# Channel mixing of a depthwise-convolution kernel: five chunks at a time on the whole array in place of chunk by chunk in four column groups

## Chip, cores and metric

The kernel runs on the 8 NeuronCores of one Trainium2 chip. Each core works on 16 of the 128 images and shares nothing with the others. The metric is the device time of the slowest core, in microseconds (us). TensorE is called PE, VectorE DVE, ScalarE ACT, GpSimd POOL, and SyncE SP, as in the profile; PEld is PE's loading of weights.

## What is computed

```python
yc  = _dwconv(xc, cen_tensor)                          # 32 channels, 3x3
yh  = _dwconv(xh, dir_tensor[:, None, :])              # 24 channels, 5 taps in a row
yv  = _dwconv(xv, dir_tensor[:, :, None])              # 24, 5 taps in a column
yd1 = _dwconv(xd1, dir_tensor[:, :, None] * eye)       # 24, 5 taps on a diagonal
yd2 = _dwconv(xd2, dir_tensor[:, :, None] * eye[:, ::-1])
out_cen = mix(cen2cen, yc) + mix(par2cen, yh + yv) + mix(dia2cen, yd1 + yd2)
od_cen  = mix(cen2dir, yc)
out_dirs = [od_cen + mix(dir2dir, t) for t in (yh, yv, yd1, yd2)]
...
x = x + _L0_conv_ref(_gn(x), ...)     # _gn: group norm, 32 groups of 4 channels
```

The input is 128 images of 128 channels and 48 x 48 pixels in f32. Each is normalised, goes through depthwise convolutions, is mixed across its channels by one 128 x 128 matrix (the `mix` calls together), and is added to the input.

## The kernel before

A core's 16 images are cut into 5 chunks each: four of 10 rows (480 pixels) and one of 8 rows (384). Chunks are numbered through, t = 0 to 79, so that chunk t belongs to image t // 5. All engines run programs that are written out by hand, and they meet at semaphores; an engine carries out its own program strictly in its written order.

For each chunk the work goes through these steps:

- ACT normalises the chunk into f32 (`normalised_chunk`, L420) and into an f16 high part (`high_part`, L426), POOL makes the f16 low part (`low_part`, L371). ACT does this 11 chunks ahead of the convolution.
- DMAs issued by SP and POOL copy high, high and low part of an image into `stacked`, where a channel has its copies in neighbouring partitions.
- PE convolves (`conv`, L718): 9 taps x 4 column groups, 36 matmuls. Column group j takes a 128 x 32 weight matrix and writes 32 partitions of `y_ps`, and the four groups of a tap run beside each other. `y_ps` has 4 buffers (`YR`), so `conv(t)` waits for `y_lo` of chunk t - 4.
- ACT turns `y_ps` into the f16 high part of y (`y_hi`, L442), DVE makes the low part (`y_lo`, L599). Both go to `y_sb`, which has 6 buffers (`YS`).
- PE mixes the channels (`mix`, L731): three products (high weights with high y, low with high, high with low), each in 4 column groups, 12 matmuls, into `out_ps`. `out_ps` has 3 buffers (`OR`): `mix(t)` waits until the residual of chunk t - 3 has been added (`added`).
- DVE adds the residual (`add_residual`, L606), which reads `out_ps` and adds into the image in SBUF; SP stores the image in two halves.

Statistics of later images run beside this: DVE's `stats_piece` (L508, `bn_stats`) and a chain of small DVE, PE (L742, L750) and ACT (L447) operations per image.

What is done when is set by tables at the top and by `mixed_by(t)`, the number of chunks that PE has mixed once it is through with step t. PE's step t is `conv(t)`, then the mixes from `mixed_by(t - 1)` up to `mixed_by(t)`. ACT's step t is `y_hi(t)`, then the normalising of chunk t + 11. DVE's step t is the residuals of the chunks from `mixed_by(t - 2)` to `mixed_by(t - 1)`, then statistics, and at its end `y_lo(t)`:

```python
for t in range(T):                                                # DVE
    chain(t, 0)
    for i in range(mixed_by(t - 2), mixed_by(t - 1)):
        add_residual(i)
    chain(t, 1)
    ...
    if t > 0:
        y_lo(t)
    chain(t, 3)
```

Before the change `mixed_by(t)` is t - 2 (at least 0), so that every step mixes one chunk and adds one residual. Below, "step +2" stands for the steps 7, 12, 17, ..., the third of an image, and +3, +4, +0, +1 for the ones after it.

Of the kernel before, what the change touches and what calls it, by code (L numbers as in the profile page):

```python
# [36 lines left out]
HW = 48  # L37
# [9 lines left out]
ROWS = [10, 10, 10, 10, 8]  # L47
NCH = len(ROWS)
# [21 lines left out]
XR = 8  # L70
NR, ER = 2, 3
YR, OR = 4, 3
YS = 6
Y_SCALE = 16.0

MIX_LAG, STORE_LAG = 3, 5
# [30 lines left out]
def build(nc, x_in, tables_in, out):  # L107
    B = x_in.shape[0]
    T = B * NCH
# [4 lines left out]
    with ctx:  # L114
        def sb(name, shape, dt):
            return ctx.enter_context(nc.sbuf_tensor(name, shape, dt))

        def ps(name, shape, dt):
            return ctx.enter_context(nc.psum_tensor(name, shape, dt))

        def sem(name):
            return ctx.enter_context(nc.semaphore(name))
# [4 lines left out]
        xn_piece = sb("xn_piece", [P, XN, CHUNK], F32)  # L127
        y_sb = sb("y_sb", [P, YS, 2, CHUNK], F16)

# [14 lines left out]
        mix_w16 = sb("mix_w16", [P, 2, P], F16)  # L144
# [12 lines left out]
        out_ps = ps("out_ps", [P, OR, 512], F32)  # L157
# [34 lines left out]
        y_lo_made = sem("y_lo_made")  # L192
        mixed = sem("mixed")
        added = sem("added")
# [16 lines left out]
        def wait(eng, s, count):  # L211
            if count > 0:
                eng.wait_ge(s, count)
# [34 lines left out]
        def across(ap, n):  # L248

            return bass.AP(tensor=ap.tensor, offset=ap.offset, ap=list(ap.ap) + [[0, n]])  # L250

        def mixed_by(t):
            return min(T, max(0, t + 1 - MIX_LAG))

        def stack_copy(eng, m, copy, part, done):

# [152 lines left out]
        def _(act):  # L409
# [28 lines left out]
            def y_hi(t):  # L438
                n = ROWS[t % NCH] * HW
                wait(act, mixed, t + 1 - YS)  # L440
                act.wait_ge(y_made, t + 1)
                nc.scalar.activation(y_sb[:, t % YS, 0, 0:n], y_ps[:, t % YR, 0:n], ACT.Identity,  # L442
                                     scale=y_scale[:, 0:1]).then_inc(y_hi_made, 1)
# [47 lines left out]
        def _(dve):  # L491
# [104 lines left out]
            def y_lo(t):  # L596
                n = ROWS[t % NCH] * HW
                dve.wait_ge(y_hi_made, t + 1)
                nc.vector.scalar_tensor_tensor(y_sb[:, t % YS, 1, 0:n], y_ps[:, t % YR, 0:n], y_scale[:, 0:1],  # L599
                                               y_sb[:, t % YS, 0, 0:n], ALU.mult, ALU.subtract).then_inc(y_lo_made, 1)  # L600

# [92 lines left out]
            for t in range(mixed_by(T - 2), T):  # L694
                add_residual(t)

        @block.tensor
        def _(pe):
            def conv(t):
# [21 lines left out]
                            start=(k == 0), stop=(k == PASSES - 1))  # L721
                mm.then_inc(y_made, 1)

            def mix(t):
                n = ROWS[t % NCH] * HW
                wait(pe, added, t + 1 - OR)
                pe.wait_ge(y_lo_made, t + 1)
                for k, (w, y) in enumerate(((0, 0), (1, 0), (0, 1))):
                    for j in range(TILES):
                        own = slice(WIDE * j, WIDE * (j + 1))  # L730
                        mm = nc.tensor.matmul(out_ps[own, t % OR, 0:n], mix_w16[:, w, own], y_sb[:, t % YS, y, 0:n],  # L731
                                              start=(k == 0), stop=(k == 2))
                mm.then_inc(mixed, 1)
# [42 lines left out]
            for t in range(T):  # L776
                conv(t)

                if t == MIX_LAG:
                    pe.wait_ge(mix_made, 1)  # L780
                for i in range(mixed_by(t - 1), mixed_by(t)):
                    mix(i)
            for t in range(mixed_by(T - 1), T):
                mix(t)

# [65 lines left out]
```

## Time and profile before

| what | value |
|---|---|
| median of 3 runs | 242.04 us (241.37 to 242.62) |
| the profiled execution | 241.9 us |
| its span, slowest core (core 5) | 240.0 us |
| spans of the 8 cores | 232.5 to 240.0 us |
| granted PE clock, means of the cores | 0.986 to 1.000 |
| PE busy | 206.3 us (86%), 4130 matmuls and as many weight loads |
| DVE, ACT, POOL busy | 175.8 (73%), 160.6 (67%), 140.1 us (58%) |

All rows below are of core 5. Its execution takes 1.9 us more than its span, before the first and after the last instruction. A row of the timeline gives the start in us from the span's beginning, the time from the first start to the last end of its instructions, the engine, the line, what is written and read, and how many instructions. Matmuls overlap each other, so the time that a group of them costs is read from its start to the start of the next group and not from its length.

### The profile page before, as it was taken

The page shows a single profiled execution, that of the slowest core. Times are in us where ns is not written, and L with a number is a line of the kernel's source. Part 1 is how long each engine was busy: PE and PEld are TensorE (multiplying, and loading weights), DVE is VectorE, ACT ScalarE, POOL GpSimd, SP SyncE. Part 2 cuts the span into 40 slices and gives each one's busy share as a digit, 9 for nine tenths or more (in the row PEclk, how much of TensorE's full clock was granted, in tenths as well). Part 3 has the DMA queues.
Part 4 walks back from the last instruction along what each step waited for, and adds up shares of the span by engine and source line. Part 5 has one row for each costly group of instructions (what it writes and reads, how often), then busy time and mean ns, then how long its engine had stood idle before and what let it go on. Part 6 is the DMA issues. An engine that isn't in the chain of part 4 may idle for free.

```text
span 240.0 us, 9683 instructions; the slowest of 8 cores (232.5 to 240.0 us)
## 1 busy us (share of the span) xinstructions
PE 206.3 (86%) x4130; PEld 164.3 (68%) x4130; DVE 175.8 (73%) x407; ACT 160.6 (67%) x253; POOL 140.1 (58%) x177
## 2 busy tenths in 40 slices
PE   0198869859895999999799897969799999999993
PEld 0055556438593797778668594957669899978991
DVE  4589998874974888978859595876859794545454
ACT  8171977969484887878768685866958888832320
POOL 9465797787633667576655838375573949460000
PEclk9999999999999999999999999999999999999999
DMA  7998994999799599999998998989796857687135
GB/s 150 291 329 274 337 323 155 310 331 342 263 285 350 223 333 357 333 360 322 341 326 295 341 306 318 299 305 329 264 302 236 288 221 275 238 294 286 59 146 197
DMA packets 21930, 68.03 MB, mean 283 GB/s; under 512 B 6016, under 2 KB 7936, under 8 KB 21888
## 3 DMA queue, kind: packets, MB, share of 16 engines
q1 hardware_dynamic: 15168, 54.50, 66.7%
q0 software_dynamic: 6720, 12.91, 16.3%
q8 instruction: 33, 0.54, 0.9%
q14 instruction: 9, 0.07, 0.1%
HBM read 19.05 MB, written 18.87 MB: 158 GB/s over the span
## 4 chain that ended last, share of the span: by engine, by line
PE 74%; DVE 12%; issue 7%; DMA 3%; ACT 2%; SPq 1%; DVEq 0%; ACTq 0%
PE y_ps L718 55%; PE out_ps L731 18%; DVE piece_stats L508 4%; DMA images<-x 3%; DVE y_sb L599 1%; DVE split L591 1%; DVE images L606 1%; ACT split L426 1%; PE stat_ps L742 1%; DVE chan_stats L512 1%; ACT xn_piece L420 1%; SPq L304 1%; ACT y_sb L442 0%; DVE mix_w L643 0%; PE stat_ps L750 0%
## 5 line engine op out<-in xcount | busy, mean ns | idle before, releaser
L718 PE MATMUL y_ps<-stacked,conv_w 128*32 128x480 f16 (+1 forms) x2880 | 175.9, 361 | 11.0 <-issue 10.9
L718 PEld LDWEIGHTS y_ps<-stacked,conv_w 128*32 128x32 f16 x2880 | 122.3, 96 | 35.9 <-issue 15.0
L371 POOL TENSOR_TENSOR split<-xn_piece,split 128x480 f16<-128x480 f32 (+1 forms) x75 | 77.1, 1034 | 62.9 <-ACT split L426 60.9
L442 ACT ACTIVATE y_sb<-y_ps,y_scale 128x480 f16<-128x480 f32 (+1 forms) x80 | 51.5, 643 | 55.3 <-PE y_ps L718 55.3
L599 DVE SCALAR_TENSOR_TENSOR y_sb<-y_ps,y_scale,y_sb 128x480 f16<-128x480 f32 (+1 forms) x80 | 55.4, 692 | 41.7 <-ACT y_sb L442 40.9
L731 PE MATMUL out_ps<-y_sb,mix_w 128*32 128x480 f16 (+1 forms) x960 | 77.4, 358 | 3.4 <-issue 3.2
L426 ACT ACTIVATE split<-images,norm_bias,norm_scale 128x480 f16<-128x480 f32 (+1 forms) x80 | 60.1, 761 | 2.5 <-DVE norm_bias L550 2.5
L420 ACT ACTIVATE xn_piece<-images,norm_bias,norm_scale 128x480 f32<-128x480 f32 (+1 forms) x71 | 53.9, 760 | 2.2 <-DMA stacked<-split 2.2
L508 DVE BATCH_NORM_STATS2 piece_stats<-images 128x6 f32<-128x480 f32 (+1 forms) x80 | 49.3, 630 | 8.0 <-DMA images<-x 8.0
L731 PEld LDWEIGHTS out_ps<-y_sb,mix_w 128*32 128x32 f16 x960 | 46.7, 96 | 11.9 <-issue 4.1
L606 DVE SCALAR_TENSOR_TENSOR images<-out_ps,images 128x480 f32<-128x480 f32 (+1 forms) x80 | 49.9, 627 | 2.2 <-PE out_ps L731 2.2
L265 POOL DMA_DIRECT2D stacked<-split x84 | 45.7, 546 | 2.5 <-issue 0.4
L742 PE MATMUL stat_ps<-chan_stats,tables 128*32 128x1 f32 x128 | 5.6, 173 | 14.5 <-DVE chan_stats L512 14.5
L742 PEld LDWEIGHTS stat_ps<-chan_stats,tables 128*32 128x32 f32 x128 | 5.8, 111 | 16.9 <-issue 10.7
L447 ACT ACTIVATE std<-stat_ps,eps 128x1 f32<-128x1 f32 x16 | 4.0, 250 | 8.8 <-PE stat_ps L750 8.8
L758 PE MATMUL out_ps<-stacked 128*96 128x480 f16 x34 | 9.6, 455 | 0.0
L522 DVE SCALAR_TENSOR_TENSOR spread<-mean_gap,chan_stats 128x1 f32<-128x1 f32 x16 | 9.1, 566 | 0.1
L350 POOL MEMSET stacked<- 128x5212 uint32 (+1 forms) x2 | 7.7, 3898 | 0.3 <-POOLq L841 0.3
L758 PEld LDWEIGHTS out_ps<-stacked 128*96 128x96 f16 x34 | 5.1, 154 | 4.0 <-issue 2.4
L750 PEld LDWEIGHTS stat_ps<-spread,tables 128*32 128x32 f32 x128 | 5.5, 111 | 2.9 <-DVE spread L522 2.4
L750 PE MATMUL stat_ps<-spread,tables 128*32 128x1 f32 x128 | 5.8, 173 | 1.3 <-DVE spread L522 1.3
L528 DVE RECIPROCAL newton<-std 128x1 f32<-128x1 f32 x16 | 2.6, 163 | 5.2 <-ACT std L447 5.1
(40 smaller groups left out, 47.8 us busy)
## 6 DMA issues: line engine op xcount, KB each, us to landing
stacked<-split SPq DMA_DIRECT2D x42, 299.8 KB, 4.0
stacked<-split POOLq DMA_DIRECT2D x84, 149.9 KB, 4.8
images<-x SPq DMA_DIRECT2D x15, 720.0 KB, 9.5
out<-images SPq DMA_DIRECT2D x15, 720.0 KB, 7.6
images<-x SPq DMA_DIRECT2D x16, 432.0 KB, 8.4
out<-images SPq DMA_DIRECT2D x15, 432.0 KB, 7.2
stacked<-split SPq DMA_DIRECT2D x6, 375.0 KB, 4.7
stacked<-split SPq DMA_DIRECT2D x6, 224.5 KB, 3.9
```

What stands on the lines that cost most here:

```text
L265: eng.dma_start(stacked[SLOTS * a + copy:SLOTS * (b - 1) + copy + 1:SLOTS, e, :, BASE:BASE + SPAN], split[SLOTS * a:SLOTS * b, n, copy // ...
L371: nc.gpsimd.tensor_tensor(rows(split[:, m % NR, 1, :], at, ROWS[c]), xn(t).rearrange("p (r w) -> p r w", w=HW), rows(split[:, m % NR, 0, : ...
L420: return nc.scalar.activation(xn(t), pixels(images[:, m % XR, :], c), ACT.Identity, bias=norm_bias[:, m % 4:m % 4 + 1], scale=norm_scale[: ...
L426: nc.scalar.activation(rows(split[:, m % NR, 0, :], ROW0[c] * PITCH, ROWS[c]), px.rearrange("p (r w) -> p r w", w=HW), ACT.Identity, bias= ...
L442: nc.scalar.activation(y_sb[:, t % YS, 0, 0:n], y_ps[:, t % YR, 0:n], ACT.Identity, scale=y_scale[:, 0:1]).then_inc(y_hi_made, 1)
L508: nc.vector.bn_stats(piece_stats[:, m % 2, c, :], pixels(images[:, s, :], c)).then_inc(stats_made, 1)
L599: nc.vector.scalar_tensor_tensor(y_sb[:, t % YS, 1, 0:n], y_ps[:, t % YR, 0:n], y_scale[:, 0:1], y_sb[:, t % YS, 0, 0:n], ALU.mult, ALU.su ...
L606: nc.vector.scalar_tensor_tensor(px, out_ps[:, t % OR, 0:ROWS[c] * HW], 1.0 / Y_SCALE, px, ALU.mult, ALU.add).then_inc(added, 1)
L718: mm = nc.tensor.matmul(y_ps[WIDE * j:WIDE * (j + 1), t % YR, 0:ROWS[c] * HW], conv_w16[:, j, k, :], rows(stacked[:, m % ER, j, :], BASE + ...
L731: mm = nc.tensor.matmul(out_ps[own, t % OR, 0:n], mix_w16[:, w, own], y_sb[:, t % YS, y, 0:n], start=(k == 0), stop=(k == 2))
L742: mm = nc.tensor.matmul(stat_ps[own, 2 * (m % 2):2 * (m % 2) + 1], group_mean[:, own], chan_stats[:, m % 2, 0:1], start=True, stop=True)
L758: nc.tensor.matmul(out_ps[0:96, 0, 0:TILES * 120], stacked[:, ER - 1, 0, 0:96], stacked[:, ER - 1, :, 0:120], start=True, stop=True)
```

## The change

```diff
-YS = 6
+YS = 9
...
         def mixed_by(t):
-            return min(T, max(0, t + 1 - MIX_LAG))
+            return max(0, t + 1 - MIX_LAG) // NCH * NCH if t + 1 - MIX_LAG < T - NCH else min(T, t + 1 - MIX_LAG)
...
+            def mix_image(m):
+                for t in range(NCH * m, NCH * (m + 1)):
+                    n = ROWS[t % NCH] * HW
+                    wait(pe, added, t + 1 - OR)
+                    pe.wait_ge(y_lo_made, t + 1)
+                    for k, (w, y) in enumerate(((0, 0), (0, 1), (1, 0))):
+                        mm = nc.tensor.matmul(out_ps[:, t % OR, 0:n], mix_w16[:, w, :], y_sb[:, t % YS, y, 0:n],
+                                              start=(k == 0), stop=(k == 2))
+                    mm.then_inc(mixed, 1)
...
-                for i in range(mixed_by(t - 1), mixed_by(t)):
-                    mix(i)
+                if mixed_by(t) - mixed_by(t - 1) == NCH:
+                    mix_image(mixed_by(t - 1) // NCH)
+                else:
+                    for i in range(mixed_by(t - 1), mixed_by(t)):
+                        mix(i)
```

`mixed_by` now stands still for five steps and then goes up by five, in step +2. There PE calls `mix_image`: the five chunks of the image before, one behind another, each by three matmuls of 128 x 128 weights where it had 12 of 128 x 32. Images 0 to 14 are mixed so, at the steps 7, 12, ..., 77; the last image is mixed chunk by chunk with the old `mix` and the old lag. `y_sb` grows to 9 buffers, because y of a chunk now waits up to eight steps for its mix.

PE's order, one image from the middle of step +2 on, before (names: `y_ps` is written by `conv`, `out_ps` by the mixes, `stat_ps` by the statistics):

```order
L718 MATMUL y_ps<-stacked,conv_w 32x480 x16
L742 MATMUL stat_ps<-chan_stats,tables 32x1 x4
L718 MATMUL y_ps<-stacked,conv_w 32x480 x20
L731 MATMUL out_ps<-y_sb,mix_w 32x384 x12
L718 MATMUL y_ps<-stacked,conv_w 32x480 x16
L750 MATMUL stat_ps<-spread,tables 32x1 x4
L718 MATMUL y_ps<-stacked,conv_w 32x480 x20
L731 MATMUL out_ps<-y_sb,mix_w 32x480 x12
L718 MATMUL y_ps<-stacked,conv_w 32x384 x36
L731 MATMUL out_ps<-y_sb,mix_w 32x480 x12
L718 MATMUL y_ps<-stacked,conv_w 32x480 x36
```

and the same stretch of the change, where the first row holds the steps +0 and +1 and the first 16 matmuls of step +2:

```order
L719 MATMUL y_ps<-stacked,conv_w 32x480 x88
L753 MATMUL stat_ps<-chan_stats,tables 32x1 x4
L719 MATMUL y_ps<-stacked,conv_w 32x480 x20
L731 MATMUL out_ps<-y_sb,mix_w 128x480 x12
L731 MATMUL out_ps<-y_sb,mix_w 128x384 x3
L719 MATMUL y_ps<-stacked,conv_w 32x480 x16
L761 MATMUL stat_ps<-spread,tables 32x1 x4
L719 MATMUL y_ps<-stacked,conv_w 32x480 x20
L719 MATMUL y_ps<-stacked,conv_w 32x384 x36
```

The mixes have left the gaps between the convolutions and stand together behind the convolution of step +2. DVE's order around the same place, from the statistics of step +2 on, before:

```order
L517 TENSOR_TENSOR mean_gap<-chan_stats,stat_ps 128x1 [waits group_mean_made]
L508 BN_STATS piece_stats<-images 128x6 [waits loaded6_0]
L522 SCALAR_TENSOR_TENSOR spread<-mean_gap,chan_stats 128x1 [waits gap_made]
L599 SCALAR_TENSOR_TENSOR y_sb<-y_ps,y_scale,y_sb 128x480 [waits y_hi_made]
L606 SCALAR_TENSOR_TENSOR images<-out_ps,images 128x384 [waits mixed]
L528 RECIPROCAL newton<-std 128x1 [waits std_made]
```

and with the change:

```order
L518 TENSOR_TENSOR mean_gap<-chan_stats,stat_ps 128x1 [waits group_mean_made]
L509 BN_STATS piece_stats<-images 128x6 [waits loaded6_0]
L523 SCALAR_TENSOR_TENSOR spread<-mean_gap,chan_stats 128x1 [waits gap_made]
L600 SCALAR_TENSOR_TENSOR y_sb<-y_ps,y_scale,y_sb 128x480 [waits y_hi_made]
L607 SCALAR_TENSOR_TENSOR images<-out_ps,images 128x480 [waits mixed] x4
L607 SCALAR_TENSOR_TENSOR images<-out_ps,images 128x384 [waits mixed]
L529 RECIPROCAL newton<-std 128x1 [waits std_made]
```

All five residuals of an image now stand behind the `y_lo` of step +2, that is behind the low part of the chunk whose convolution PE has finished just ahead of the five mixes.

## Rows read from the trace of the kernel before

**Rows 1.** The page's chain of work that ended last, shares of the span by line.

```profile
PE y_ps L718 55%; PE out_ps L731 18%; DVE piece_stats L508 4%; DMA images<-x 3%; DVE y_sb L599 1%; DVE split L591 1%; DVE images L606 1%; ACT split L426 1%; PE stat_ps L742 1%; DVE chan_stats L512 1%; ACT xn_piece L420 1%; SPq L304 1%; ACT y_sb L442 0%; DVE mix_w L643 0%; PE stat_ps L750 0%
```

**Rows 2.** Timeline of PE, steps +1 to +3 of an image.

```profile
121.74 2.06 PE L718 MATMUL y_ps<-stacked,conv_w 128*32 128x480 f16 x36
123.58 0.83 PE L731 MATMUL out_ps<-y_sb,mix_w 128*32 128x480 f16 x12
124.19 1.05 PE L718 MATMUL y_ps<-stacked,conv_w 128*32 128x480 f16 x16
...
126.09 0.74 PE L731 MATMUL out_ps<-y_sb,mix_w 128*32 128x384 f16 x12
126.58 1.09 PE L718 MATMUL y_ps<-stacked,conv_w 128*32 128x480 f16 x16
```

**Rows 3.** Timeline of PE, a convolution of 384 pixels and the mix behind it.

```profile
63.50 1.69 PE L718 MATMUL y_ps<-stacked,conv_w 128*32 128x384 f16 x36
64.98 0.82 PE L731 MATMUL out_ps<-y_sb,mix_w 128*32 128x480 f16 x12
```

**Rows 4.** Timeline of DVE, steps +2 and +3; brackets: idle before, and its releaser.

```profile
125.23 0.65 DVE L606 SCALAR_TENSOR_TENSOR images<-out_ps,images 128x480 f32<-128x480 f32 x1
...
127.13 0.72 DVE L599 SCALAR_TENSOR_TENSOR y_sb<-y_ps,y_scale,y_sb 128x480 f16<-128x480 f32 x1
127.77 0.55 DVE L606 SCALAR_TENSOR_TENSOR images<-out_ps,images 128x384 f32<-128x384 f32 x1
```

**Rows 5.** Timeline of ACT: steps +3 and +4, and the start of a step +2.

```profile
102.47 0.66 ACT L442 ACTIVATE y_sb<-y_ps,y_scale 128x480 f16<-128x480 f32 x1 [0.26 <-PE y_ps L718]
103.03 0.70 ACT L420 ACTIVATE xn_piece<-images,norm_bias,norm_scale 128x384 f32<-128x384 f32 x1
103.63 0.70 ACT L426 ACTIVATE split<-images,norm_bias,norm_scale 128x384 f16<-128x384 f32 x1
104.58 0.58 ACT L442 ACTIVATE y_sb<-y_ps,y_scale 128x384 f16<-128x384 f32 x1 [0.26 <-PE y_ps L718]
105.06 0.77 ACT L420 ACTIVATE xn_piece<-images,norm_bias,norm_scale 128x480 f32<-128x480 f32 x1
105.74 0.77 ACT L426 ACTIVATE split<-images,norm_bias,norm_scale 128x480 f16<-128x480 f32 x1
...
126.44 0.66 ACT L442 ACTIVATE y_sb<-y_ps,y_scale 128x480 f16<-128x480 f32 x1 [0.52 <-PE y_ps L718]
```

**Rows 6.** Warm-up matmuls over the array (96 of 128 columns): line view, timeline of PEld.

```profile
L758 PEld LDWEIGHTS out_ps<-stacked x34: 122/122/203, 11.9 to 20.9; 128*96 128x96 f16 x34
L758 PE MATMUL out_ps<-stacked x34: 364/364/632, 11.9 to 21.1; 128*96 128x480 f16 x34
...
16.69 4.31 PEld L758 LDWEIGHTS out_ps<-stacked 128*96 128x96 f16 x21 [0.20 <-issue]
```

**Rows 7.** Chain in order of time: from DVE's statistics to PE's start on them.

```profile
43.13 0.04 issue
43.17 0.24 PE stat_ps L742 x8
```

**Rows 8.** Waits of PE on core 5 (total us, times, longest), and of core 3.

```profile
PE y_ps L718 <- issue: 10.9, 7, 2.6
PE out_ps L731 <- issue: 3.2, 2, 1.9
...
PE y_ps L718 <- issue: 4.5, 4, 2.6
```

**Rows 9.** Chain in order of time: two of PE's waits for nothing that the profile shows.

```profile
118.13 1.76 issue
...
131.81 1.07 issue
```

**Rows 10.** Timeline of ACT and PE at steps 7 and 8, the first image.

```profile
44.58 0.66 ACT L442 ACTIVATE y_sb<-y_ps,y_scale 128x480 f16<-128x480 f32 x1
...
44.78 1.02 PE L718 MATMUL y_ps<-stacked,conv_w 128*32 128x480 f16 x16
```

## The prediction

> **What bounds the kernel now.** I read the chain that ended last first: 55% of the span is the convolution's matmuls and 18% the mixes [rows 1]. So PE's own stream is the limit, and the question is what the change does to that stream.
>
> PE's timeline gives the prices. A convolution of 480 pixels costs 1.84 us (121.74 to 123.58), one with statistics inside 1.90 (124.19 to 126.09), a mix of 480 pixels 0.61 (123.58 to 124.19) and of 384 pixels 0.49 (126.09 to 126.58) [rows 2]; a convolution of 384 pixels costs 1.48 [rows 3]. The reader is to see that a mix's 12 matmuls take the time of three: 0.61 / 3 = 0.203 us for each product, since the four column groups run beside each other. The same rate comes out of the convolution, 1.84 / 9 = 0.204.
>
> The third view is the waits of PE: 14.1 us (10.9 + 3.2) in which it waits for nothing that the profile shows, inside runs of matmuls whose neighbours need the same data [rows 8]. Two of them lie 13.7 us apart [rows 9], about one image of PE's instructions: (36 + 12) x 2 x 5 + 32 for statistics = 512. I take them for a late supply of instructions. That is an inference; core 3 has only 4.5 us of it in its convolutions [rows 8].
>
> **The change part by part.**
>
> *Three wide matmuls for twelve narrow ones: 0 us.* The whole array's nearest row is the warm-up, 96 columns wide and 480 long: 21 weight loads in 4.31 us, 0.205 us each, with the loads of 0.12 us beside the matmuls [rows 6]. That is the pace of a column quadruple. So the five mixes of an image cost 4 x 0.61 + 0.49 = 2.93 us either way.
>
> *Going from column groups to the whole array and back.* No row shows it without some other wait in front. A single matmul lasts 0.36 us where the next starts 0.205 after it [rows 6], so the bounds are 0 and 0.36 us for each passage, and I take the difference, 0.16: the part of the last matmul that its successor would otherwise overlap. The passage in is hidden by the wait below, the one back is paid. The Trainium skill, "TensorEngine Tiling (Array Packing)", Key Properties, says that a change of tiling mode drains the engine, which speaks against this change; by that rule the passage would cost an estimated 0.16 us fifteen times, 2.4 us, and without it nothing.
>
> *The wait that the change adds.* This is the large term. `out_ps` has three buffers, so the fourth mix of an image waits for the first residual. Before, that residual was added steps earlier. Now DVE's order puts all five residuals behind `y_lo` of step +2, which needs `y_hi` from ACT, which needs the convolution that ends just where the mixes begin. Let s be the time at which PE can start the first mix (126.09 in [rows 2]). ACT starts `y_hi` at 126.44 = s + 0.35 [rows 5], DVE `y_lo` at 127.13 = s + 1.04, and the operation behind it at 127.77 = s + 1.68; a residual of 480 pixels lasts 0.65 [rows 4]. So the first residual is done at s + 2.33, and PE sees it 0.04 later [rows 7]. PE has done three mixes at s + 1.83. The wait is 2.37 - 1.83 = 0.54 us.
>
> *ACT is late by then.* Without mixes between them the convolutions of the steps +3, +4, +0, +1, +2 follow each other at 1.84, 1.48, 1.84, 1.84 and 1.90 us. ACT's steps cost 0.56 + 0.60 + 0.60 = 1.76 (+3), 0.48 + 0.68 + 0.68 = 1.84 (+4) and 0.56 + 0.68 + 0.68 = 1.92 (+0, +1) from start to start [rows 5]. Against the convolution that ends during each, ACT falls behind by 0.28, 0.00, 0.08 and 0.02, together 0.38 us; it makes this good during the next mixes. Bounds are 0 and 0.38 + 0.3 (should POOL's low parts hold ACT up); I take 0.38, and 0 for the last two mixed images, since ACT has normalised the last chunk by step 69. `y_ps` has four buffers, so the convolutions themselves don't wait for this.
>
> *The rest of the five mixes.* The fourth mix starts at s + 2.37 + 0.38 = s + 2.75, with its first weights not yet loaded (0.12, bounds 0 and 0.2 [rows 6]), and ends at s + 3.48. The second residual is done by s + 2.71 + 0.65 = s + 3.36, in time. The fifth mix ends at s + 3.97, the passage back at s + 4.13. Against 2.93 that is 1.20 us for an image, 0.82 without ACT's lag. Later residuals are on DVE alone, which then still waits for PE's statistics in step +3; stores start up to two steps later, and the eight image buffers cover that.
>
> *The first image* costs more, because before, its mixes lay in gaps of PE that exist anyway. `y_hi` of step 7 starts at 44.58, held by ACT's normalising and not by PE [rows 10]. So: `y_lo` at 45.27, the first residual from 45.91 to 46.56, the fourth mix from 46.60 to 47.33, the fifth to 47.82, back to convolving at 47.98. Before, step 8 began at 44.78 [rows 10]: 3.2 us lost.
>
> *The supply of instructions.* 75 chunks lose 9 matmuls and 9 loads each; an image has 422 PE instructions where it had 512, 18% fewer. Scaled so, the 14.1 us fall by 2.5. A fetch that falls into the mixes with their wait is hidden too: I add a quarter of that again, 0.6. Together -3.1; bounds 0 and -14.1, with core 3's 4.5 in between (-9.6).
>
> *The last image*, mixed as before, and nine buffers for y: 0. Nothing waits for y's buffers, since `y_hi` needs the mix of nine chunks before.
>
> Sum: 3.2 + 12 x 1.20 + 2 x 0.82 - 3.1 = +16.1 us. On the profiled execution's 241.9 (0.1 under the median shown) that is 258.0 us.
>
> **The rivals.**
>
> *A. The supply of instructions recovers* (the other side). PE's new waits give the fetch time, and all of its late arrivals go: -14.1. The place is the ten-odd stalls inside the convolutions. With the lowest prices above (no ACT lag, no passage, no load: 14 x 0.54 + 2.9 = 10.5 us) the sum is -3.6, 238 us. It decides as soon as more than 10.5 us of the 14.1 go. For it: the stalls differ much between cores [rows 8], so they are no fixed price. Against: all costs would have to be at their lower ends, and eight cores must all be lucky, as the slowest one counts.
>
> *B. Weight loads of the whole array are not hidden.* Then a mix costs 3 x 0.12 = 0.37 more. The first three end at s + 2.93 and not before the residual at 2.75; the last two pay six loads where one was counted: 0.18 + 0.61 = 0.79 more per image, 258.0 + 15 x 0.79 = 270 us. Against it stand the 21 loads at 0.205 us [rows 6]. The Trainium skill, "TensorE: Matmul & The Clock Gate", Part 3, What overlaps and what doesn't, states that a load overlaps running matmuls only where its row group differs, which in whole-array matmuls it never does; the warm-up at 0.205 us speaks against that here, so the rule gets a small chance.
>
> *C. The wait isn't there.* If the first residual came early enough, only 14 passages (2.2 us) and the first image would stay, whose five mixes from 44.29 (0.49 before 44.78) would end 2.6 us later than the one before, against -3.1: 1.7, 244 us. It would need DVE to reach the residual within 1.8 us of s, while `y_hi` and `y_lo` alone take 1.3 after a start at 0.35.
>
> **How the numbers follow.** Forecast 0.73; B 0.12; A 0.09; C 0.06. The forecast case reaches down to 247 us, with the wait's terms at their lowest (10.5) and the supply at -5, between -3.1 and core 3's -9.6; and up to 269, with ACT's lag 0.3, the passage 0.20 and the load 0.08 higher (14 x 0.58 = 8.1) and nothing gained in the supply (3.1). B lies at 270. The range is 247 to 270 us; A and C stay out. A measurement here can tell 0.5%, 1.2 us, from no change. Faster by more: A less what of it ends near the tipping point, 0.08. Within: that part of A and the lower part of C, 0.04. Slower: the forecast, B and the rest of C, 0.88.
>
> **What would show it.** Right: PE waits before the mixes for the residual (`images`, L606 before) once per image, about 0.9 us each, 13 us in all; a fourth mix starting some 2.8 us after the first, the convolution of step +3 about 4.1 us after it; wide matmuls 0.2 us apart. In that view a pace above 0.3 would be B; no such waits, C; idle "issue" time on PE near zero on every core, A. Wrong in a way not listed: ACT or POOL late enough that convolutions wait for `y_lo`.

## The result and the profile after

The changed kernel takes 259.75 us (median of 4 runs, 258.91 to 260.84) against 242.33 us before (4 runs, 241.37 to 243.02): a ratio of 1.0724, with 1.0668 to 1.0781 as its 95% interval. In some executions the cores of one die run longer at a lower clock, and all ratios here leave those executions out on both sides, while the medians hold every one. The forecast was 258.0 us. The total lies near it, but two of its terms were far off, in opposite directions.

The profiled execution took 260.84 us; its slowest core is now core 6, with a span of 259.0 us (the cores: 253.7 to 259.0, mean granted clocks 0.974 to 0.998). The chain of the page by line, in place of [rows 1]:

```profile
PE y_ps L719 20%; ACT y_sb L443 11%; ACT xn_piece L421 9%; DVE spread L523 8%; DVE y_sb L600 8%; PE out_ps L731 7%; DMA images<-x 7%; DVE piece_stats L509 6%; ACT split L427 5%; DVE images L607 5%; DVE split L592 1%; POOL stacked L266 1%; SPq L305 0%; DVE chan_stats L513 0%; DVE mix_w L644 0%
```

Where PE's own stream made the chain before, the chain now changes over between PE, ACT and DVE in every image. An operation on 128 x 1 values, `spread`, holds 8% of the span. The waits of PE on core 6 (us in total, times, longest), to be held against [rows 8]:

```profile
PE out_ps L731 <- DVE images L607: 20.6, 15, 2.9
PE stat_ps L753 <- DVE chan_stats L513: 17.3, 5, 10.8
...
PE stat_ps L753 <- issue: 0.3, 1, 0.3
```

The wait for the residual is there once per image as forecast, but it is 20.6 us and not 13. The waits for nothing that the profile shows are gone: 0.3 us here, at most 1.7 on any core, where core 5 had 10.9 + 3.2 before. PE's timeline on core 6 shows a burst of mixes:

```profile
131.72 2.00 PE L731 MATMUL out_ps<-y_sb,mix_w 128*128 128x480 f16 x9
135.25 1.27 PE L731 MATMUL out_ps<-y_sb,mix_w 128*128 128x480 f16 x6 [1.53 <-DVE images L607]
136.45 1.02 PE L719 MATMUL y_ps<-stacked,conv_w 128*32 128x480 f16 x16
```

Nine wide matmuls last 2.00 us, so the whole array runs at the pace of [rows 6]. The fourth mix starts 3.53 us after the first (135.25 - 131.72; forecast 2.75), and convolving goes on 1.20 us after that (136.45 - 135.25; forecast 1.38). The burst costs 4.73 us (136.45 - 131.72) where five mixes cost 2.93: 1.80 more, against 1.20 in the forecast.

DVE, ACT and POOL in the same burst, from their timelines on core 6; DVE's rows answer to [rows 4]:

```profile
132.09 1.91 DVE L523 SCALAR_TENSOR_TENSOR spread<-mean_gap,chan_stats 128x1 f32<-128x1 f32 x1
133.93 0.70 DVE L600 SCALAR_TENSOR_TENSOR y_sb<-y_ps,y_scale,y_sb 128x480 f16<-128x480 f32 x1
...
132.17 0.66 ACT L443 ACTIVATE y_sb<-y_ps,y_scale 128x480 f16<-128x480 f32 x1
...
127.43 3.42 POOL L266 DMA_DIRECT2D stacked<-split  x6
130.86 3.12 POOL L372 TENSOR_TENSOR split<-xn_piece,split 128x480 f16<-128x480 f32 x3
```

ACT's `y_hi` ends at 132.83 (132.17 + 0.66), so `y_lo` could start there. It starts at 133.93, because DVE is still in `spread`. `spread` needs 1.91 us for 128 numbers and ends at 134.00, with POOL's three low parts (130.86 + 3.12 = 133.98). It had started in the second of them, which runs from 131.89, and waited for the third as well. They stand back to back because POOL was busy with its six DMA issues for 3.42 us while ACT ran on. In the kernel before, too, `spread` (126.42 + 0.65 = 127.07) ended with a low part of POOL's (125.99 + 1.07 = 127.06), and it lasted 0.65 us; the first two rows below are of its timelines of POOL and DVE on core 5, and the line view (busy us and mean ns of one behind the first bar) gives `spread` a mean of 566 ns:

```profile
125.99 1.07 POOL L371 TENSOR_TENSOR split<-xn_piece,split 128x480 f16<-128x480 f32 x1 [1.40 <-ACT split L426]
...
126.42 0.65 DVE L522 SCALAR_TENSOR_TENSOR spread<-mean_gap,chan_stats 128x1 f32<-128x1 f32 x1
...
L522 DVE SCALAR_TENSOR_TENSOR spread<-mean_gap,chan_stats 128x1 f32<-128x1 f32 x16 | 9.1, 566 | 0.1
```

and the same line after the change:

```profile
L523 DVE SCALAR_TENSOR_TENSOR spread<-mean_gap,chan_stats 128x1 f32<-128x1 f32 x16 | 22.8, 1424 | 0.1
```

The Trainium skill, "SBUF — State Buffer", Who interferes with whom, says that a DVE instruction with two inputs in SBUF contends with a GpSimd instruction that reads SBUF, and that the ports which the two share are an exclusive lock. The trace agrees: `spread` reads `mean_gap` and `chan_stats`, and its end is POOL's end. It shows two things besides. DVE does not get in between POOL's second and third low part, but waits for both. And the residuals, the same kind of operation with one of their inputs in PSUM, are not held: the five of this burst take 2.80 us from 134.55, 0.56 each, while POOL makes its next low part from 134.26 to 135.33.

Nine of the fifteen bursts are like this one, with `spread` at 1.90 to 3.23 us. In the first three it lasts 0.81 to 0.88 us. There the wait has other reasons: in the second burst ACT is late (`y_hi` starts 2.01 us after the first mix, 60.32 against 58.31), and the third is told below.

Two other places in PE's timeline on core 6 matter. First the first image and one near the end, where ACT has nothing left to normalise:

```profile
47.74 1.02 PE L719 MATMUL y_ps<-stacked,conv_w 128*32 128x480 f16 x16
...
219.79 2.00 PE L731 MATMUL out_ps<-y_sb,mix_w 128*128 128x480 f16 x9
222.23 1.27 PE L731 MATMUL out_ps<-y_sb,mix_w 128*128 128x480 f16 x6 [0.45 <-DVE images L607]
223.43 2.89 PE L719 MATMUL y_ps<-stacked,conv_w 128*32 128x480 f16 x56
```

Step 8 starts at 47.74 where it started at 44.78 [rows 10]: 2.96 us lost, forecast 3.2. The burst at 219.79 costs 3.64 us, 0.71 over the 2.93; forecast 0.82. There are three such bursts, one more than I counted. Secondly, two longer waits with a lower clock behind them:

```profile
77.65 1.64 PE L731 MATMUL out_ps<-y_sb,mix_w 128*128 128x480 f16 x6 [2.59 <-DVE images L607]
...
164.57 2.34 PE L731 MATMUL out_ps<-y_sb,mix_w 128*128 128x480 f16 x6 [2.86 <-DVE images L607]
```

The view by windows of the same core (us; busy time and count of PE, PEld, DVE, ACT, POOL; granted PE clock; DMA share; GB/s):

```profile
77.65:81.00 3.35, 3.35 (x34) 1.35 (x38) 2.20 (x4) 0.00 (x0) 0.00 (x0) 0.61 0.46 168
81.00:84.00 3.00, 3.00 (x72) 1.72 (x64) 1.87 (x8) 1.60 (x4) 0.00 (x0) 0.86 0.99 204
164.50:167.00 2.50, 2.42 (x10) 0.87 (x14) 1.85 (x5) 0.00 (x0) 0.00 (x0) 0.50 0.22 91
167.00:171.00 4.00, 4.00 (x56) 1.71 (x52) 1.74 (x7) 0.44 (x2) 0.00 (x0) 0.55 0.98 293
```

After the waits of 2.59 and 2.86 us PE ran for some microseconds at or near the lower of its two levels (1.2 GHz), and six mixing matmuls took 1.64 and 2.34 us in place of 1.27. Worked out from the four rows, the clock costs 3.35 x 0.39 + 3.00 x 0.14 + 2.50 x 0.50 + 4.00 x 0.45 = 4.8 us of this core's span. What sets it off is not settled by this: after the wait of 2.34 us at 62.64 the granted clock stayed at 1.00. Nor is it the change's alone. Core 5, the slowest before, had next to none of it, but core 6 had two such stretches before the change too, worth 3.4 us by its mean granted clock of 0.986 over 239.7 us. One follows a wait of 2.28 us, and 36 matmuls of a convolution there take 3.68 us in place of 2.06:

```profile
52.46 3.68 PE L718 MATMUL y_ps<-stacked,conv_w 128*32 128x480 f16 x36 [2.28 <-issue]
```

The 2.86 us are `spread` again, which there lasts 3.23 us: it starts near the end of the first of four low parts (4.14 us together) and waits for the other three. Before the 2.59 us DVE stood 2.18 us behind the load of an image:

```profile
160.09 3.23 DVE L523 SCALAR_TENSOR_TENSOR spread<-mean_gap,chan_stats 128x1 f32<-128x1 f32 x1
...
159.16 4.14 POOL L372 TENSOR_TENSOR split<-xn_piece,split 128x480 f16<-128x480 f32 x4
...
74.98 0.66 DVE L509 BATCH_NORM_STATS2 piece_stats<-images 128x6 f32<-128x480 f32 x1 [2.18 <-DMA images<-x]
```

### The profile page after: what moved, and what is told of

It reads as the page before. It is cut to its first block, busy times and chain, and to the rows that moved or that the text cites. A ratio compares the mean times of both kernels' runs of the same rounds, so it can differ in the third digit from the quotient of the medians.

```text
span 259.0 us, 8330 instructions; the slowest of 8 cores (253.7 to 259.0 us)
## 1 busy us (share of the span) xinstructions
PE 215.4 (83%) x3455; PEld 141.4 (55%) x3455; DVE 190.6 (74%) x407; ACT 157.3 (61%) x253; POOL 139.3 (54%) x177
## 4 chain that ended last, share of the span: by engine, by line
DVE 31%; PE 28%; ACT 26%; DMA 7%; issue 5%; POOL 1%; SPq 1%; ACTq 0%; DVEq 0%; POOLq 0%
PE y_ps L719 20%; ACT y_sb L443 11%; ACT xn_piece L421 9%; DVE spread L523 8%; DVE y_sb L600 8%; PE out_ps L731 7%; DMA images<-x 7%; DVE piece_stats L509 6%; ACT split L427 5%; DVE images L607 5%; DVE split L592 1%; POOL stacked L266 1%; SPq L305 0%; DVE chan_stats L513 0%; DVE mix_w L644 0%
## 5 line engine op out<-in xcount | busy, mean ns | idle before, releaser
L719 PE MATMUL y_ps<-stacked,conv_w 128*32 128x480 f16 (+1 forms) x2880 | 153.2, 366 | 0.1
L719 PEld LDWEIGHTS y_ps<-stacked,conv_w 128*32 128x32 f16 x2880 | 110.9, 97 | 29.2 <-issue 8.4
L731 PE MATMUL out_ps<-y_sb,mix_w 128*128 128x480 f16 (+1 forms) x225 | 50.4, 367 | 20.6 <-DVE images L607 20.6
L731 PEld LDWEIGHTS out_ps<-y_sb,mix_w 128*128 128x128 f16 x225 | 19.3, 99 | 51.4 <-DVE images L607 31.3
L607 DVE SCALAR_TENSOR_TENSOR images<-out_ps,images 128x480 f32<-128x480 f32 (+1 forms) x80 | 45.2, 624 | 0.7 <-PE out_ps L731 0.6
L523 DVE SCALAR_TENSOR_TENSOR spread<-mean_gap,chan_stats 128x1 f32<-128x1 f32 x16 | 22.8, 1424 | 0.1
L753 PE MATMUL stat_ps<-chan_stats,tables 128*32 128x1 f32 x128 | 4.2, 181 | 17.7 <-DVE chan_stats L513 17.3
L753 PEld LDWEIGHTS stat_ps<-chan_stats,tables 128*32 128x32 f32 x128 | 2.8, 109 | 23.0 <-DVE chan_stats L513 11.7
L761 PEld LDWEIGHTS stat_ps<-spread,tables 128*32 128x32 f32 x128 | 4.3, 119 | 4.6 <-DVE spread L523 1.9
L358 POOL TENSOR_SCALAR images<-images,norm_scale,norm_bias 128x480 f32<-128x480 f32 x2 | 2.4, 1182 | 5.4 <-DVE norm_bias L551 5.4
```

Source lines behind the costliest of these rows:

```text
L523: nc.vector.scalar_tensor_tensor(spread[:, :], mean_gap[:, :], mean_gap[:, :], chan_stats[:, m % 2, 1:2], ALU.mult, ALU.add).then_inc(spre ...
L607: nc.vector.scalar_tensor_tensor(px, out_ps[:, t % OR, 0:ROWS[c] * HW], 1.0 / Y_SCALE, px, ALU.mult, ALU.add).then_inc(added, 1)
L719: mm = nc.tensor.matmul(y_ps[WIDE * j:WIDE * (j + 1), t % YR, 0:ROWS[c] * HW], conv_w16[:, j, k, :], rows(stacked[:, m % ER, j, :], BASE + ...
L731: mm = nc.tensor.matmul(out_ps[:, t % OR, 0:n], mix_w16[:, w, :], y_sb[:, t % YS, y, 0:n], start=(k == 0), stop=(k == 2))
```

## The experiments

Two questions were open. The first is what lengthens the burst: `spread` behind POOL, the order of DVE's work, or the whole array. The second is why the waits for nothing that the profile shows went away: fewer instructions on PE, the place at which they fall due, or the traffic of the DMAs. The times of before that the ratios refer to were taken on the same chip as the experiment.

**Changed kernel, `spread` with one tensor input.** `mean_gap` and `chan_stats` enter as scalars of a `tensor_scalar`, which reads one tensor.

```diff
-nc.vector.scalar_tensor_tensor(spread[:, :], mean_gap[:, :], mean_gap[:, :], chan_stats[:, m % 2, 1:2],
-                               ALU.mult, ALU.add)
+nc.vector.tensor_scalar(spread[:, :], mean_gap[:, :], mean_gap[:, :], chan_stats[:, m % 2, 1:2],
+                        ALU.mult, ALU.add)
```

> The changed kernel with one DVE instruction rewritten: the spread of step +2 (mean_gap squared plus the channel variance) is made by a tensor_scalar with one tensor input and two per-partition scalars, in place of a scalar_tensor_tensor with two tensor inputs from SBUF. Theory 1: the old form waits until POOL's running low parts are through (1.91 us where it took 0.65 before), and so holds y_lo, the first residual and the fourth mix. Then the instruction takes 0.15 to 0.25 us, the first mix of an image stands about 2.75 us ahead of the fourth in place of 3.53, twelve images gain 0.8 us each, the half-speed stretches of PE's clock behind waits above 2.5 us go too, and the time falls from 259.75 to 246 to 251 us. Rival: the spread is long for another reason (its semaphore, or small DVE instructions behind each other); then it stays near 1.9 us and the time stays at 258 to 261 us.

Measured: 247.36 us, ratio 1.0193 (1.0113 to 1.0272). Of PE's, DVE's and POOL's timelines on its slowest core:

```profile
129.46 2.00 PE L731 MATMUL out_ps<-y_sb,mix_w 128*128 128x480 f16 x9
131.93 1.27 PE L731 MATMUL out_ps<-y_sb,mix_w 128*128 128x480 f16 x6 [0.48 <-DVE images L607]
...
129.83 0.26 DVE L523 TENSOR_SCALAR spread<-mean_gap,chan_stats 128x1 f32<-128x1 f32 x1
130.59 0.72 DVE L600 SCALAR_TENSOR_TENSOR y_sb<-y_ps,y_scale,y_sb 128x480 f16<-128x480 f32 x1 [0.51 <-ACT y_sb L443]
...
128.59 3.11 POOL L372 TENSOR_TENSOR split<-xn_piece,split 128x480 f16<-128x480 f32 x3
```

`spread` is done in 0.26 us while the same three low parts run on POOL. `y_lo` now waits for ACT, and the fourth mix starts 2.47 us after the first in place of 3.53. One instruction form is worth 259.75 - 247.36 = 12.4 us of the 17.4 that the change costs. One part of the expectation missed: the stretches of low clock are still there (0.50 from 44 to 46 and from 64 to 66 us on this core, mean 0.984), though no wait for a residual is longer than 2.0 us.

**Changed kernel, the burst in four column groups.** The five mixes stay together, but each has its 12 narrow matmuls again.

```diff
-mm = nc.tensor.matmul(out_ps[:, t % OR, 0:n], mix_w16[:, w, :], y_sb[:, t % YS, y, 0:n], ...)
+for j in range(TILES):
+    own = slice(WIDE * j, WIDE * (j + 1))
+    mm = nc.tensor.matmul(out_ps[own, t % OR, 0:n], mix_w16[:, w, own], y_sb[:, t % YS, y, 0:n], ...)
```

> The changed kernel, whose five mixes in a row are made again by 12 matmuls of 128 x 32 weights in column groups in place of three of 128 x 128: the burst alone, an image has 512 PE instructions again. Theory 1: the loss is the wait for the first residual and does not depend on the width, and it was the smaller number of instructions that ended PE's unexplained waits; so these come back in part (4 to 10 us over the run, some hidden behind the wait for the residual) and the time is 262 to 270 us. Rival a: the waits for the residual give the supply of instructions its time, whatever their number; then no unexplained waits, and 258 to 261 us. Rival b: wide matmuls or the passages between modes cost something themselves; then this is faster than the change, below 257 us.

Measured: 257.95 us, ratio 1.0627 (1.0554 to 1.07). PE on its slowest core:

```profile
131.17 2.01 PE L733 MATMUL out_ps<-y_sb,mix_w 128*32 128x480 f16 x36
134.81 1.28 PE L733 MATMUL out_ps<-y_sb,mix_w 128*32 128x480 f16 x24 [1.64 <-DVE images L607]
135.92 1.01 PE L719 MATMUL y_ps<-stacked,conv_w 128*32 128x480 f16 x16
```

The burst costs 4.75 us (135.92 - 131.17), as with wide matmuls; from the fourth mix to the next convolution it is 1.11 in place of 1.20. The width of the matmuls is worth about 0.1 us per image. PE has its 512 instructions per image again, and still no wait for nothing that the profile shows is listed on any of the eight cores. That the waits fell with the number of instructions, as I had assumed in the forecast, doesn't hold.

**Kernel before, mixed chunk by chunk on the whole array.** The same exchange of narrow for wide, without the standing together.

```diff
-for j in range(TILES):
-    own = slice(WIDE * j, WIDE * (j + 1))
-    mm = nc.tensor.matmul(out_ps[own, t % OR, 0:n], mix_w16[:, w, own], y_sb[:, t % YS, y, 0:n], ...)
+mm = nc.tensor.matmul(out_ps[:, t % OR, 0:n], mix_w16[:, w, :], y_sb[:, t % YS, y, 0:n], ...)
```

> The kernel before, whose mixes are made by three matmuls of 128 x 128 weights each, but chunk by chunk as before, with six buffers for y: the wide matmuls alone, 422 PE instructions for an image, two passages between column groups and the whole array for each of 80 chunks. Theory 1: fewer instructions end most of PE's unexplained waits (14.1 us on the slowest core), and a passage costs between 0 and 0.16 us each way: with free passages 228 to 232 us, with 0.16 us for one of the two 241 to 244 us, for both 253 to 258 us. Rival: it is the waits of the burst that ended the unexplained ones; then these stay at 8 to 14 us, and the time is 242 us plus the passages.

Measured: 246.52 us, ratio 1.0148 (1.0082 to 1.0213). PE on core 1:

```profile
120.62 2.06 PE L718 MATMUL y_ps<-stacked,conv_w 128*32 128x480 f16 x36
122.61 0.78 PE L729 MATMUL out_ps<-y_sb,mix_w 128*128 128x480 f16 x3
123.32 2.06 PE L718 MATMUL y_ps<-stacked,conv_w 128*32 128x480 f16 x36
```

The convolution takes 1.99 us and the mix 0.71, where they took 1.84 and 0.61 [rows 2]: 0.25 us per chunk for going to the whole array and back. The Trainium skill, "TensorEngine Tiling (Array Packing)", Key Properties, says that a change of tiling mode drains the engine; this run agrees and gives it the 0.25 us. Over 80 chunks that would be 20 us. The kernel got only 1.5% slower; here too the unexplained waits are down, to between 0.8 and 2.3 us on each core.

**Changed kernel, two residuals ahead of `spread` and `y_lo`.** The first two residuals of a burst move into DVE's step +2.

```diff
+def early(t):
+    return 2 if mixed_by(t) - mixed_by(t - 1) == NCH else 0
...
-for i in range(mixed_by(t - 2), mixed_by(t - 1)):
+for i in range(mixed_by(t - 2) + early(t - 1), mixed_by(t - 1)):
     add_residual(i)
...
+for i in range(mixed_by(t - 1), mixed_by(t - 1) + early(t)):
+    add_residual(i)
 chain(t, 2)
```

> The changed kernel with the residuals of an image's first two chunks moved on DVE from behind y_lo of step +2 to ahead of the spread and of y_lo in the same step. Theory 1: the fourth and fifth mix then find their buffers free, PE's 20 us of waits for the residual fall under 2 us, an image takes 12.2 to 12.5 us in place of 14.0, and the time falls to 232 to 238 us, below the kernel before. Rival: DVE itself has become the limit around the burst (five residuals and the spread in one place), y_lo comes so late that convolutions of the steps +3 to +1 wait for it, and the time stays above 245 us.

Measured: 241.92 us, ratio 1.0048 (0.9989 to 1.0108). Waits and timeline of PE on its slowest core:

```profile
PE out_ps L736 <- DVE images L607: 2.7, 2, 2.1
PE y_ps L724 <- issue: 2.4, 3, 1.6
```
```profile
126.56 3.09 PE L736 MATMUL out_ps<-y_sb,mix_w 128*128 128x480 f16 x15
129.59 1.02 PE L724 MATMUL y_ps<-stacked,conv_w 128*32 128x480 f16 x16
...
141.88 1.02 PE L724 MATMUL y_ps<-stacked,conv_w 128*32 128x480 f16 x16
```

The 15 matmuls run through without a wait, the burst costs 3.03 us (129.59 - 126.56), and an image 12.29 (141.88 - 129.59). So the whole of the change's net loss hung on where the first residuals stand in DVE's order. The total that I expected was too low: I had put a gain on top of the kernel before, though its undisturbed images have no such wait either, and the time lost in the first image stays.

**Kernel before, `spread` with one tensor input** (the edit of the first experiment).

> The kernel before with the spread rewritten to one tensor input, and nothing else. Theory 1: there a single low part of POOL runs beside the spread, which lasts 0.65 us and ends before y_hi is done, so that y_lo does not wait for it: the same time as before within 0.5% (241 to 243.5 us), with a spread of 0.15 to 0.25 us. Rival: the spread has cost time before as well, or the new form is faster in itself; then over 1% less (below 240 us).

Measured: 241.1 us, ratio 0.9987 (0.9931 to 1.0044), no difference. `spread` takes 260 ns, in place of 566, but PE's few waits for it stay (1.3 to 4.3 us on the cores before, 2.2 to 3.8 now). The block by POOL is in both kernels; only in the changed one do `y_lo` and the residuals behind it hold PE up.

**Two residuals first, and the burst in column groups** (the edits of the second and the fourth experiment together).

> Two residuals first, with the five mixes made by 12 matmuls in column groups again: PE has no waits for residuals, and 512 PE instructions for an image. Theory 1: it is the number of instructions that decides on PE's unexplained waits; then these rise from 0.2 to 3.3 us on a core (two residuals first, wide) to 5 to 12 us, and the time from 241.9 to 245 to 250 us. Rival a: mixes that stand together end these waits whatever their number; then they stay under 3.5 us, and the time is 240 to 242 us, since the passages to the whole array and back fall away (0.1 us an image by the two bursts that ran). Rival b: both count; between.

Measured: 240.54 us, ratio 1.0001 (0.995 to 1.0053). PE on its slowest core, core 3, around one image:

```profile
141.37 1.10 PE L724 MATMUL y_ps<-stacked,conv_w 128*32 128x480 f16 x16
...
153.52 1.02 PE L724 MATMUL y_ps<-stacked,conv_w 128*32 128x480 f16 x16
```

An image takes 12.15 us (153.52 - 141.37). The unexplained waits are 1.1 to 5.7 us on the eight cores, with as many instructions per image as before the change, where they were 4.9 to 14.1. That lies between the 0.2 to 3.3 us of the wide version and the kernel before. So the number of instructions does not decide it alone even where PE has no long waits for residuals; that it has a smaller part is not excluded.

**Two residuals first, images 0 and 1 chunk by chunk,** to win back the first image; and the same with the one-input `spread`.

```diff
 def mixed_by(t):
-    return max(0, t + 1 - MIX_LAG) // NCH * NCH if t + 1 - MIX_LAG < T - NCH else min(T, t + 1 - MIX_LAG)
+    n = min(T, max(0, t + 1 - MIX_LAG))
+    return n // NCH * NCH if 2 * NCH <= n < T - NCH else n
```

> Two residuals first, and the images 0 and 1 mixed chunk by chunk in column groups as the last one is. Theory 1: the first burst stands in the start-up, where ACT and DVE hold PE and mixes chunk by chunk lie in gaps; so step 8 starts at 44.4 to 45.5 us again in place of 46.7 to 48.7, the second image gains little, and the time falls by 2 to 4 us to 238 to 240 us, 1% below the kernel before. Rival: the start-up is set by statistics and loads, and what PE gains there it waits for later; then the time stays within 1 us of 241.9.

> The same as the run with the first two images by chunk, and the spread with one tensor input. Theory 1: the spread comes behind two residuals here, when POOL's low parts are through or nearly so (0.21 and 0.28 us in two images looked at), so that there is next to nothing to gain: within 1 us of the run without it. Rival: in some images POOL is later, the spread is long there, and the waits of PE that are left (2 to 4 us a core) go: 1 to 3 us less, 236 to 238 us.

Measured: 242.57 us, ratio 1.0102 (1.0058 to 1.0145), and 242.65 us, ratio 1.0083 (1.0032 to 1.0133). The time won at the start (step 8 begins at 45.18 and 45.30 on the cores shown) is lost again in the first burst: PE on core 3 of the first and on core 2 of the second has one long wait for a residual. In the second, DVE stands 4.60 us behind the load of an image there, ahead of the two early residuals:

```profile
PE out_ps L737 <- DVE images L608: 3.4, 1, 3.4
```
```profile
PE out_ps L737 <- DVE images L608: 3.6, 1, 3.6
...
74.21 0.66 DVE L510 BATCH_NORM_STATS2 piece_stats<-images 128x6 f32<-128x480 f32 x1 [4.60 <-DMA images<-x]
```

The one-input `spread` adds nothing here, since the residuals stand ahead of it. The unexplained waits are 1.5 to 7.9 us on the cores of the first, whose profiled execution was the longest of its twelve (245.52 us), and 2.2 to 5.7 us in the second.

**Kernel before, with 86 and with 172 more PE instructions at the start,** to move the place in an image at which a supply of instructions would fall due. Some of the 34 warm-up matmuls are replaced by short ones of 8 columns; the second run has 20 long and 100 short ones.

```diff
-WARM_UP = 34
+WARM_UP, SHORT = 24, 53
...
+for k in range(SHORT):
+    nc.tensor.matmul(out_ps[0:96, 0, 0:8], stacked[:, ER - 1, 0, 0:96],
+                     stacked[:, ER - 1, 0, 0:8], start=True, stop=True)
```

> The kernel before with its warm-up made of 24 long and 53 short matmuls (8 columns) in place of 34 long ones, 86 PE instructions more in the program ahead of the first convolution and nothing else: the warm-up's result is never read. An image is 512 PE instructions and PE's unexplained waits lie about one image apart, so they recur at one place of the image; this moves that place by a sixth of an image. Theory 2: what the bursts changed is where in an image the supply of instructions falls due, against the DMA traffic there; then the waits change clearly here too, from 5 to 14 us a core to under 4 or over 12, and the time by over 1%. Rival a: what counts is the traffic over the image as a whole, or PE's pace, wherever the supply falls due; then 5 to 14 us a core and 240 to 244 us again.

> The same with 20 long and 100 short matmuls in the warm-up, 172 PE instructions more, a third of an image. Theory 2: the waits change clearly in this run or in the one with 86, to under 4 us a core in one of the two, and the time with them (below 238 us). Rival a: 5 to 14 us a core and 240 to 244 us in both.

Measured: 239.75 us, ratio 0.9894 (0.9834 to 0.9953), and 240.98 us, ratio 0.9968 (0.9927 to 1.0009). The unexplained waits stay, on the eight cores between 1.9 and 11.4 us in the first and between 2.5 and 8.7 in the second. The place alone isn't what decides; why the first gains 1.1% was not followed up.

**Both kernels with short stores,** to take DMA traffic away. Of the images 0 to 14 these kernels write only the first 48 pixels of each half and leave out the rest.

```diff
-sp.dma_start(half(out_d[m, :, :], h), half(images[:, m % XR, :], h))
+sp.dma_start(half(out_d[m, :, :], h)[:, 0:HW],
+             half(images[:, m % XR, :], h)[:, 0:HW])
```

> The kernel before, with the stores of the images 0 to 14 cut to the first 48 pixels of each half: these images are left unwritten but for two rows, and 17 of the 68 MB that the DMAs move fall away; all waits and all work of the other engines stay. Theory 3: PE's unexplained waits are a supply of instructions that comes late because the DMA engines are near full; then they fall from 5 to 14 us a core to under 3 us, and the time to 228 to 234 us. Rival: the waits are PE's own (decoding, or something inside the core that the traffic does not touch); then they stay at 5 to 14 us, and the time above 238 us.

> The changed kernel with the same short stores (images 0 to 14 left unwritten but for two rows). Theory 3 with theory 1: the change's loss is the wait for the first residual behind the spread and y_lo, on engines inside the core, and it has next to no unexplained waits left to lose; so an image still takes 14.0 us and the time falls by what the start-up gains alone, to 254 to 259 us. Rival: the DMA traffic has a part in the wait (stores that start late collide with loads, and DVE's statistics wait for these); then the image's time falls clearly below 14.0 us and the time below 252 us.

Measured: before, 230.35 us, ratio 0.9566 (0.9516 to 0.9615); after, 258.31 us, ratio 1.0711 (1.0659 to 1.0764). The page's DMA line and PE's waits on the slowest core of the first:

```profile
DMA packets 21930, 51.07 MB, mean 224 GB/s; under 512 B 9856, under 2 KB 11776, under 8 KB 21888
```
```profile
PE y_ps L719 <- issue: 0.9, 1, 0.9
PE out_ps L732 <- issue: 0.2, 1, 0.2
```

With 51.07 MB in place of 68.03, and no instruction of PE's changed, the unexplained waits fall to between nothing and 1.4 us on each core, and the time by 11 us. They depend on the traffic of the DMAs. The changed kernel gains almost nothing from the same cut; PE on core 1 of the second:

```profile
119.87 1.02 PE L720 MATMUL y_ps<-stacked,conv_w 128*32 128x480 f16 x16
...
132.66 1.27 PE L732 MATMUL out_ps<-y_sb,mix_w 128*128 128x480 f16 x6 [1.53 <-DVE images L608]
133.86 1.02 PE L720 MATMUL y_ps<-stacked,conv_w 128*32 128x480 f16 x16
```

Its image still takes 13.99 us (133.86 - 119.87), with the same wait of 1.53, and PE waits 19.2 us for residuals on this core in place of 20.6. What the change costs arises in the main between the engines of a core. Traffic has a part in a single burst: the third, where DVE had stood behind a load, waits 0.20 us here in place of 2.59.

## Why the prediction was right and where it was wrong

The direction and the mechanism were right: a wait for the first residual ahead of the fourth mix, once per image, and no way round it in DVE's order. By its steps:

- *Three wide matmuls for twelve narrow ones, 0 us:* right (2.00 us for nine; the column-group burst takes as long). Rival B, with weight loads that are not hidden, is out.
- *The passage:* 0.16 us expected on the way back. The fourth and fifth mix with the way back took 1.20 us where they were to take 1.38 (load, mixes and passage). Measured by itself, in and out, it is 0.25.
- *The first image:* 2.96 for 3.2. *The images without normalising:* 0.71 and less for 0.82, in three images.
- *The wait of the other images was mis-sized.* The prediction put `y_lo` 0.38 us late for ACT's lag, and priced POOL only in a bound of 0.3, as something that might hold up ACT. In fact ACT was hardly late: `y_hi` starts 0.45 us after the first mix in the burst shown, where 0.35 without and 0.73 with the lag was reckoned, and it is clearly late only in the second burst (2.01). DVE was held, by an operation that I left out of the sum: `spread`, ahead of `y_lo`. Its row of before, 0.65 us for 128 numbers where its neighbour `mean_gap` needs 0.15, showed that something held it. I took it as a duration that would stay the same. The fourth mix came 3.53 us after the first, not 2.75. With one tensor input it is 2.47, which is 0.10 above the forecast without ACT's lag (2.37): `y_hi` starts 0.44 us after the first mix there, and not 0.35.
- *The supply of instructions was mis-sized the other way.* -3.1 was taken, scaled by the number of PE's instructions; the waits fell from 14.1 to 0.3 us, -13.8. The premise of rival A came true, and its outcome not, since the other terms were far above their lower ends. The scaling itself was wrong: with the old number of instructions they go too where the burst waits for its residuals, and fall to 1.1 to 5.7 us where it doesn't.
- *The clock was not in the sum:* 4.8 us on the slowest core after the change, next to nothing on the slowest core before.

Against the sum, in spans: the idle time for residuals after the first image is 20.6 - 0.70 = 19.9 us (0.70 is the first image's own). Each of 14 bursts loses 0.27 more, 0.17 in the tail of the third mix (3.53 - 1.83 - 1.53) and 0.10 on the way back, 3.8 together: 23.7 where 16.0 was reckoned (12 x 1.20 + 2 x 0.82). With the first image's 2.96, the clock's 4.8 and the supply's -13.8 that makes 17.7 of the 19.0 us between the spans. Of the 1.3 that are left, 1.13 is a wait of PE for statistics in the second image, ahead of its burst, which the forecast did not have and core 5 did not show before; what makes it was not traced. The 0.70 and the 1.13 are read here:

```profile
46.54 1.27 PE L731 MATMUL out_ps<-y_sb,mix_w 128*128 128x480 f16 x6 [0.70 <-DVE images L607]
...
57.08 0.24 PE L753 MATMUL stat_ps<-chan_stats,tables 128*32 128x1 f32 x8 [1.13 <-DVE chan_stats L513]
```

So the nearness of 258.0 to 259.75 is luck and no merit of the sum: waits and clock came out 12.5 us dearer than reckoned (7.7 + 4.8), the supply 10.7 us cheaper. These sizes hold one core, the slowest before, against another, the slowest after. On core 6 alone the unexplained waits fell by 8.4 us (8.7 to 0.3) and the clock cost 1.4 more (4.8 - 3.4), so both terms are smaller there; that the waits for residuals came out dearer than the sum had them is the same.

What stays open: why kernels whose mixes stand together have fewer unexplained waits, with traffic and, in column groups, instructions as before. The kernels that start as early as before the change have more of them (1.5 to 7.9 and 2.2 to 5.7 us) than the wide one that loses time in its first image (0.2 to 3.3), but the narrow one that loses it too (1.1 to 5.7) lies between. That fits a total which the traffic sets, so that PE gives back what it gains, but no run shows it. What sets off the stretches of low clock is open too. None of the versions clearly beats the kernel before: two residuals first with column groups equals it, and the run 1.1% below it changes only the warm-up.

## What to carry to other kernels

Where a small operation lasts several times as long as one of its kind beside it, look for who ends at the same moment before its duration goes into a sum: a price that is really a wait grows with what it waits for. When steps are put together on one engine, follow every instruction that stands between the new producer and the new consumer in the other engines' orders, the tiny ones too; moving two residuals ahead was worth some 18 us here, and changing one instruction's form 12. And idle time that the profile gives to nobody should not be scaled by a cause until one run has changed that cause alone.

## What the hardware showed unexpectedly

- A DVE operation on 128 x 1 values with two tensor inputs in SBUF waits until a row of POOL operations is through: 1.91 us, from inside the second to the end of the third; 3.23 us, from inside the first to the end of the fourth. With its operands as scalars it takes 0.26 us beside three such operations.
- PE's waits for nothing that the profile shows hang on DMA traffic: 4.9 to 14.1 us per core at 68.03 MB, at most 1.4 at 51.07 MB.
- Changing between column groups and the whole array, in and out, costs 0.25 us for each chunk mixed between convolutions.
- After waits of 2.59 and 2.86 us PE's granted clock fell to 0.61 and 0.50 for the next stretch, though the engine had work again at once. After one of 2.34 us it stayed at 1.00.
